# The last block of 128 rows made as two halves of 64 rows in a fused SASRec scoring kernel

**Profiler page.** One profiled execution on the slowest core, in us unless ns is written; L12 is line 12 of the kernel. 1 busy time (PEld: TensorE's weight loads), 2 busy tenths in 40 slices (PEclk: granted clock), 3 DMA queues, 4 the chain that ended last, 5 costly groups with the idle time before them and its releaser, 6 DMA issues.

```text
span 568.1 us, 16062 instructions
## 1 busy us (share of the span) xinstructions
PE 443.9 (78%) x6680; PEld 274.2 (48%) x6696; DVE 379.3 (67%) x987; ACT 323.0 (57%) x405; POOL 276.4 (49%) x262
## 2 busy tenths in 40 slices
PE   0013857798889879688989998949999999998773
PEld 0012447557456746656654565526654665443331
DVE  2735375999986898999997588846994766613000
ACT  0000512655652765565677666926786578787674
POOL 5777777777757787777778467700000000000000
PEclk9999965999895989999998999989999999999797
DMA  5536887865865767653278868972134246488698
GB/s 108 26 27 94 28 78 28 80 79 41 63 74 27 81 26 79 27 27 25 26 165 107 165 116 103 124 159 97 51 148 182 86 165 261 182 339 336 255 407 324
DMA packets 29111, 68.37 MB, mean 120 GB/s; under 512 B 8016, under 2 KB 12016, under 8 KB 29040
## 3 DMA queue, kind: packets, MB, share of 16 engines
q0 software_dynamic: 8192, 8.40, 35.8%
q1 hardware_dynamic: 20848, 58.95, 27.1%
HBM read 16.13 MB, written 51.20 MB: 119 GB/s over the span
## 4 chain that ended last, share of the span: by engine, by line
PE 36%; DVE 7%; ACT 5%; issue 5%; DMA 5%; ACTq 0%; DVEq 0%
PE dbl L1105 31%; PE dbl L1110 5%; DMA scores_out<-ost 5%; ACT ost L1007 2%; ACT FT L996 1%; ACT zq L862 1%; DVE fin L740 1%; DVE fin L742 0%; DVE fin L738 0%; DVE seq2T L607 0%; DVE seq L539 0%; DVE zq L598 0%; DVE seq L536 0%; DVE offs L547 0%; DVE st L613 0%
## 5 line engine op out<-in xcount | busy, mean ns | idle before, releaser
L384 POOL DMA_INDIRECT emb<-item_emb,idx x256 | 274.9, 1074 | 93.9 <-issue 90.8
L1007 ACT ACTIVATE ost<-dbl 128x1000 f32<-128x1000 f32 x100 | 99.2, 1003 | 34.2 <-PE dbl L1105 27.2
L1105 PE MATMUL dbl<-items,FT 64*128 64x500 f32 x400 | 108.3, 639 | 12.2 <-ACT ost L1007 5.1
L1110 PE MATMUL dbl<-ident,seq 128*128 128x128 f32 x256 | 38.7, 300 | 49.3 <-DVE seq L473 48.4
L1110 PEld LDWEIGHTS dbl<-ident,seq 128*128 128x128 f32 x256 | 31.4, 154 | 60.9 <-issue 36.9
L1105 PEld LDWEIGHTS dbl<-items,FT 64*128 64x128 f32 x400 | 34.5, 192 | 49.7 <-issue 41.5
L862 ACT ACTIVATE seqT<-dbl 128x1024 f32<-128x1024 f32 x16 | 16.4, 1024 | 52.7 <-PE dbl L1110 52.5
L862 ACT ACTIVATE KT<-dbl,vec 128x1024 f32<-128x1024 f32 x32 | 35.5, 1109 | 13.4 <-PE dbl L1105 13.4
L1105 PEld LDWEIGHTS dbl<-halves,xT 128*128 128x128 f32 x256 | 35.2, 220 | 15.1 <-issue 15.0
L467 DVE TENSOR_TENSOR seq<-emb,pos 128x1024 f32<-128x1024 f32 x16 | 19.6, 1226 | 31.5 <-DMA emb<-item_emb,idx 31.1
L1105 PE MATMUL dbl<-halves,xT 128*128 128x2 f32 x256 | 36.5, 273 | 2.7 <-DVE st L553 2.0
(11 more groups left out here) (169 smaller groups left out, 837.6 us busy)
## 6 DMA issues: line engine op xcount, KB each, us to landing
scores_out<-ost SPq DMA_DIRECT2D x100, 500.0 KB, 3.5
items<-items_t SPq DMA_DIRECT2D x25, 250.0 KB
emb<-item_emb,idx POOLq DMA_INDIRECT x256
zq<-tri_c SPq DMA_DIRECT2D x1, 384.0 KB, 3.0
wbd<-weights SPq DMA_DIRECT2D x2, 160.0 KB, 3.8
KT<-ids_tok SPq DMA_DIRECT2D x1, 128.0 KB, 2.0
KT<-ids_last SPq DMA_DIRECT2D x2, 64.0 KB, 2.5
ident<-ident_c SPq DMA_DIRECT2D x1, 64.0 KB, 2.2
```

Source lines behind the costliest of these rows:

```text
L384: pool.indirect_dma_start(out=emb[:, u, D * t:D * t + D], out_offset=None, in_=item_emb, in_offset=bass.IndirectOffsetOnAxis(ap=idx[:, col ...
L1007: act.activation(ost[:, q % OUTS, :, :], home["L", j][:, :].rearrange("p (h n) -> p h n", h=2)[:, :, 0:NB], ACT.Copy).then_inc(l_out, 1)
L1105: return pe.matmul(o, l, r, start=start, stop=True, skip_group_check=True)
L1110: last = pe.transpose(bank[:, P * j:P * j + P], src[:, P * j:P * j + P], ident[:, :])
```

**Old kernel.**

- median of 3 runs: 570.11 us (564.2 to 575.41)
- profiled execution: 569.87 us, span 568.1 us
- PE busy: 443.9 us (78%)
- DVE busy: 379.3 us (67%)
- ACT busy: 323.0 us (57%)
- POOL busy: 276.4 us (49%)
- written to HBM: 51.20 MB
- share of `PE dbl L1105` in the chain that ended last: 31%

**Computes.**

```python
seq = (item_emb[input_ids] + pos_emb[None]) * mask
for i in range(2):
    x = _layernorm(seq, ln1_g[i], ln1_b[i]); q = x
    x = _mha(q, seq, Wq[i], bq[i], Wk[i], bk[i], Wv[i], bv[i]) + q
    x = _layernorm(x, ln2_g[i], ln2_b[i]); res = x
    x = jax.nn.relu(x @ W1[i] + b1[i]) @ W2[i] + b2[i]
    seq = (x + res) * mask
seq_emb = _layernorm(seq, lnf_g, lnf_b)[:, -1, :]
return seq_emb @ out_item_emb.T          # 512 x 25000 float32, 51.2 MB
```

**Patch.** Blocks 0 to 2 stay as they are. The last block is split: step 6 and step 7 each run a final chain of their own (`ROUNDS`), on 32 columns instead of 64, and each makes the features of 64 rows. Each half's scores are 13 pieces: 12 of 64 rows x 2000 items, which fill a PSUM buffer of 128 x 1000 with four products of 64x64 weights (rows 0 to 63 of the buffer hold items chunk 2c, rows 64 to 127 chunk 2c+1), and one of 64 rows x 1000 items. A piece is evicted by one ScalarE instruction and stored by two DMAs of 64 rows. The pieces of step 6 (stage `M`) stand in body 10, one behind each unit of block 2 (stage `L`); those of step 7 are body 11. Body 12 has no products any more.

```diff
@@ order of PSUM buffers
-            ("seqT", 0, 0, 2), ("PT", 1, 1, 1), ("L", 0, 4, 0), ("centre", 0, 2, 3),
+            ("seqT", 0, 0, 2), ("PT", 1, 1, 1), ("L", 0, 4, 0), ("M", 0, 4, 1), ("centre", 0, 2, 3),
...
+        ROUNDS = {1: 0, 3: 1, 5: 2, 6: 3, 7: 4}
+        def width(i):
+
+            return FC if i < STEPS - 2 else LC
...
             if stage == "L":
-                return 1 <= i <= STEPS and (p < CH // 2 or i % 2 == 1)
-            return 0 <= i < STEPS and (stage not in FINAL or i % 2 == 1)
+                return i == STEPS - 1 or 1 <= i < STEPS - 1 and (p < CH // 2 or i % 2 == 1)
+            if stage == "M":
+                return i == STEPS - 2
+            return 0 <= i < STEPS and (stage not in FINAL or i in ROUNDS)
...
+        def place(stage, i, j):
+
+            if stage == "M" or i == STEPS - 1:
+                return STEPS - 2 + (stage == "L"), j, True
+            return (i - 1) // 2, (j if i % 2 else (CH + 1) // 2 + j), False
...
+        def features(i):
+
+            if i < STEPS - 2:
+                return FT[:, ROUNDS[i], :]
+            return FT[:, NT - 1, D * (i % 2):D * (i % 2) + D]
@@ stores
-            for q in range(NT * CH):
-                b, c = by_unit[q]
+            for q in range(UNITS):
+                b, c, half = by_unit[q]
+                slot = ost[:, q % OUTS, :, :].rearrange("p h n -> p (h n)")
                 sp.wait_ge(l_out, q + 1)
...
+                else:
+                    m = NC if c < CH // 2 else NB
+                    for e in range(2):
+                        sp.dma_start(out[D * b:D * b + D, 2 * NC * c + m * e:2 * NC * c + m * e + m],
+                                     slot[D * e:D * e + D, 0:m]).then_inc(l_st[q % OUTS], 16)
@@ final chain, on each of its engines
-                b = i // 2
+                if i not in ROUNDS:
+                    return
+                b, w = ROUNDS[i], width(i)
...
-                final(dve.tensor_scalar(fv, side[:, P:P + FC], EPS, None, ALU.add))
+                final(dve.tensor_scalar(fv[:, 0:w], side[:, P:P + w], EPS, None, ALU.add))
@@ products
+            def product(i, j, stage="L"):
+
+                if not runs(stage, j, i):
+                    return
+                q = unit[stage, i, j]
+                b, c, half = by_unit[q]
+                of = features(b if half else 2 * b + 1)
+                pe.wait_ge(f_act, (ROUNDS[b if half else 2 * b + 1] + 1) * NF_ACT)
+                for k in range(len(GROUPS)):
+                    pe.wait_ge(l_load[k], GROUPS[k] * 16)
+                free(pe, stage, i, j)
+                to = home[stage, j]
+                if not half:
+                    for h in range(2):
+                        mm(to[:, W * h:W * h + NB], of[D * h:D * h + D, :], items[D * h:D * h + D, c, :]).then_inc(l_mm, 1)
+                    return
+                if c == CH // 2:
+                    for h in range(2):
+                        mm(to[D * h:D * h + D, 0:NB], of[D * h:D * h + D, :],
+                           items[D * h:D * h + D, 2 * c, :]).then_inc(l_mm, 1)
+                    return
+                for e in range(2):
+                    for h in range(2):
+                        o = h ^ e
+                        last = mm(to[D * o:D * o + D, W * h:W * h + NB], of[D * h:D * h + D, :],
+                                  items[D * h:D * h + D, 2 * c + o, :])
+                        if e == 1:
+                            last.then_inc(l_mm, 1)
@@ body, after each product(n - 4, j) and drain(n - 4, j)
-                if 1 <= n - 4 <= STEPS:
+                if 0 < n - 4 < STEPS:
                     product(n - 4, 1)
+                    product(n - 4, 1, "M")
@@
-                if 0 < n - 3 < STEPS and (n - 3) % 2:
+                if 0 < n - 3 < STEPS:
                     final_sums(n - 3)
```

More of the change, by code:

```diff
@@ L292, in build, with columns @@
         }
+        ROUNDS = {1: 0, 3: 1, 5: 2, 6: 3, 7: 4}
+        assert STEPS == 8
+        def width(i):
+            return FC if i < STEPS - 2 else LC
+        def columns(i):
+            return slice((i + 1) * LC - width(i), (i + 1) * LC)
         home = {(stage, p): dbl[d] for stage, p, k, d in TURNS}
@@ L308, in build, with stored @@
                     holder[d] = stage, p, n - k
[L309 to L317, removed]
+                    if stage in "LM":
+                        unit[stage, n - k, p] = len(unit)
+        def place(stage, i, j):
+            if stage == "M" or i == STEPS - 1:
+                return STEPS - 2 + (stage == "L"), j, True
+            return (i - 1) // 2, (j if i % 2 else (CH + 1) // 2 + j), False
+        by_unit = {q: place(*key) for key, q in unit.items()}
+        UNITS = len(unit)
+        assert UNITS == (NT - 1) * CH + 2 * (CH // 2 + 1)
+        def stored(q):
+            return sum(32 if by_unit[r][2] else 16 for r in range(q % OUTS, q + 1, OUTS))
         def free(eng, stage, i, p):
@@ L703, in final_sums @@
             def final_sums(i):
[L704 to L705 removed]
+                if i not in ROUNDS:
+                    return
+                b, w = ROUNDS[i], width(i)
                 dve.wait_ge(f_pe, b * NF_PE + F_P1)
[L707 removed]
+                final(dve.tensor_scalar(fqm[:, 0:w], side[:, P:P + w], 0.0, None, ALU.not_equal))
                 settled()
[L709 removed]
+                final(dve.scalar_tensor_tensor(out=fza[:, 0:w], in0=side[:, P + FC:P + FC + w], scalar=v1(BV1), in1=fqm[:, 0:w],
                                                op0=ALU.add, op1=ALU.mult))
             def final_var(i):
[L713 removed]
+                if i not in ROUNDS:
+                    return
+                b, w = ROUNDS[i], width(i)
                 dve.wait_ge(f_pe, b * NF_PE + F_P3)
[L715 removed]
+                final(dve.tensor_scalar(fv[:, 0:w], side[:, P:P + w], EPS, None, ALU.add))
             def final_var2(i):
[L718 removed]
+                if i not in ROUNDS:
+                    return
+                b, w = ROUNDS[i], width(i)
                 dve.wait_ge(f_pe, b * NF_PE + F_P8)
[L720 removed]
+                final(dve.tensor_scalar(fv[:, 0:w], side[:, P:P + w], EPS, None, ALU.add))
             n_final = [0]
@@ L739, in final_root @@
                     settled()
-                    final(dve.scalar_tensor_tensor(out=ft, in0=ft, scalar=-0.5, in1=fy, op0=ALU.mult, op1=ALU.mult))
+                    final(dve.scalar_tensor_tensor(out=ft[:, 0:w], in0=ft[:, 0:w], scalar=-0.5, in1=fy[:, 0:w], op0=ALU.mult, op1=ALU.mult))
                     settled()
-                    final(dve.scalar_tensor_tensor(out=fy, in0=ft, scalar=1.5, in1=fy, op0=ALU.add, op1=ALU.mult))
+                    final(dve.scalar_tensor_tensor(out=fy[:, 0:w], in0=ft[:, 0:w], scalar=1.5, in1=fy[:, 0:w], op0=ALU.add, op1=ALU.mult))
@@ L743, in final_root @@
                     settled()
             def final_norm(i):
-                b = i // 2
-                final_root()
+                if i not in ROUNDS:
+                    return
+                b, w = ROUNDS[i], width(i)
+                final_root(w)
                 dve.wait_ge(f_act, b * NF_ACT + F_C)
-                final(dve.tensor_tensor(fzn, fzc, fy, ALU.mult))
+                final(dve.tensor_tensor(fzn[:, 0:w], fzc[:, 0:w], fy[:, 0:w], ALU.mult))
             def final_norm2(i):
-                b = i // 2
@@ L759, in final_out @@
+                b, w = ROUNDS[i], width(i)
                 dve.wait_ge(f_pe, b * NF_PE + F_P6)
-                final(dve.scalar_tensor_tensor(out=fzy, in0=side[:, P:P + FC], scalar=v1(B21), in1=fzx,
+                final(dve.scalar_tensor_tensor(out=fzy[:, 0:w], in0=side[:, P:P + w], scalar=v1(B21), in1=fzx[:, 0:w],
                                                op0=ALU.add, op1=ALU.add))
                 settled()
-                final(dve.tensor_tensor(fzy, fzy, mlast[:, b * FC:b * FC + FC], ALU.mult))
+                final(dve.tensor_tensor(fzy[:, 0:w], fzy[:, 0:w], mlast[:, columns(i)], ALU.mult))
@@ L786, in body @@
                     front_norm(n - 1, 0)
-                if 0 < n - 4 < STEPS and (n - 4) % 2:
+                if 0 < n - 4 < STEPS:
                     final_norm2(n - 4)
@@ L968, in final_centre @@
             def final_centre(i):
-                b = i // 2
+                if i not in ROUNDS:
+                    return
+                b, w = ROUNDS[i], width(i)
                 act.wait_ge(f_pe, b * NF_PE + F_P2)
-                act.activation(fzc, side[:, P:P + FC], ACT.Copy).then_inc(f_act, 1)
-                act.activation(fzs, side[:, P:P + FC], ACT.Square).then_inc(f_act, 1)
+                act.activation(fzc[:, 0:w], side[:, P:P + w], ACT.Copy).then_inc(f_act, 1)
+                act.activation(fzs[:, 0:w], side[:, P:P + w], ACT.Square).then_inc(f_act, 1)
@@ L974, in final_affine @@
             def final_affine(i):
-                act.wait_ge(f_dve, i // 2 * NF_DVE + F_ZN)
```

(135 more changed lines are left out.)

70 lines of the change are left out of this document (42 added, 28 removed), and 18 rows, old and new, of the table TURNS.

**Forecast.** The prediction took the kernel to be bound by writing scores, with a hole before it. Tail 20 us less, body 10 11 us more, body 9 about 2 us more: net 7 us less, 563 us, range 556.5 to 570 us.

**Effect.** Run time went up by 5.0%.

| | before | changed |
|---|---|---|
| median | 571.43 us (564.2 to 575.41, 4 runs) | 595.43 us (592.49 to 599.33, 4 runs) |
| ratio | | 1.0503, 95% interval 1.0348 to 1.0658 |
| profiled execution | 569.87 us, span 568.1 us | 597.72 us, span 595.9 us |

The kernel got 5% slower, where 563 us had been forecast. Executions of one kernel differ, and some are over 1.5% slower than its fastest: medians are of all of them, ratios leave the slower ones out, and stretches are compared from the end of body 8 on, as a profiled execution can be a slower one.

What follows compares the result with a forecast made beforehand.

Steps and rivals of the forecast that it cites:

- 25 units at the DMA's pace, "11 us more": Body 10 must make 25 units at 1.26 us of DMA or 1.11 us of TensorE each: some 32.5 us, 11 us more.
- two stores for a piece move the same bytes: Storing each piece by two stores was taken to move the same bytes; no extra time was put on it.
- the tail, 19.3 us: After the last features: 15.8 us of stores plus about 3.5 us, 20 us less than 39.3 us; restart shrinks, evictions still queued.
- body 9, "about 2 us": Body 9 (487 to 507.4 us) gets a final chain, with waits in program order: about 2 us more.
- the four products of 64x64 weights do overlap: In the pieces' matmuls, four 64x64 products overlap: eight 500-column instructions, about 1.2 us for a full piece.
- the named risk for "slower": Quadrant products overlap only in pairs: piece 2.2 us, body 10 about 46, tail 30; slower by over 2% had chance 0.07.

**Why the prediction was wrong.**

The forecast was 563 us, 7 us less than before; the kernel took 595.43 us, 5% more (ratio 1.0503, interval 1.0348 to 1.0658).

**The main cause: two faults in what the change brought along, about 13 us each.** One is a rotation of PSUM buffers that the new pieces broke, so that TensorE and ScalarE took turns; the other is that each piece was stored by two DMAs of 64 contiguous partitions. From the end of body 8 (where the features of block 2 are ready) to the end of the kernel, the kernel before took 81.2 us and the changed one 106.2 us. With the PSUM buffers of the new pieces put in strict rotation that stretch took 93.3 us; with one 128-row store for each piece instead of two of 64 rows, 92.8 us; with both, 81.4 us. Together they explain 24.8 of the 25.0 us. These are stretches of one profile each; the medians went from 595.43 us to 582.07, 582.24 and 572.98 us. The two kernels with 128-row stores move the same bytes but leave out the right places of the last block's scores.

- **Step that failed first: body 10 (which makes block 2's last 12 units and now the first half's 13 pieces) with 25 units at the DMA's pace, "11 us more".** From the first matmul of its unit 0 to the last features it took 55.6 us instead of 21.4, 34.2 us more. The step priced each unit by its busiest engine (1.26 us of DMA, 1.11 us of TensorE) and so assumed that the three PSUM buffers keep TensorE and ScalarE apart. They did up to unit 4. Units 5 to 11 are each given the buffer of the piece just before them, so each must wait for that piece's eviction: make two, evict two, start again, about 5.1 us for two. Two at the DMA's pace would have been 2.5 us. The clock fell while TensorE kept stopping: it was granted 0.99 up to unit 4 and 0.65 from there, and over body 10 the same 195 matmul instructions kept TensorE busy for 39.4 us; with the rotation put right the clock was 0.98 and they took 29.5 us. Two rounds of the alternation took 5.2 us each where the granted clock was 0.50 during their matmuls (1.2 GHz), and two took 3.4 us where it was 1.00 (2.4 GHz), the latter in the kernel with 128-row stores and the broken rotation. The buffer numbers stand in `TURNS`; reading them in the order of the program would have shown it. Apart from this, the sum was a microsecond off: 25 units at 1.26 us are 31.5 us, where it put 32.5. With both faults mended body 10 took 36.0 us, 14.6 us more than before.

- **Step that failed as badly: "two stores for a piece move the same bytes".** They do, but more slowly. With just the last block's stores of the kernel before split into partitions 0 to 63 and 64 to 127, its tail went from 39.3 to 51.7 us (249 GB/s) and the kernel to 581.72 us (ratio 1.0233, 1.0155 to 1.0311). The number of stores is not to blame. Split into even and odd partitions, the same two stores of 64 rows gave a tail of 40.1 us (ratio 1.0023, 0.9978 to 1.0068); split by columns, 41.1 us. So a DMA that reads one contiguous half of the partitions was the slower one. (It also writes consecutive output rows; no run held that apart.) With the rotation put right the DMA engines were 0.92 busy in body 10 and moved 308 GB/s; with whole stores as well they were 0.95 busy and moved 378 GB/s. The Trainium skill, page "SBUF — State Buffer", section "Door 1: The DMA port swizzle", says that partitions 0 to 63 reach only 8 of the 16 ports and 64 to 127 the other 8, and the section "Can I just issue two DMAs to hit both halves?" that two such transfers in flight hardly help each other. The trace agrees in direction (249 GB/s where whole stores gave 327 over the tail), and the even and odd partitions, which by that port map reach both groups, ran at 320 GB/s.

- **Step that was mis-sized: the tail, 19.3 us.** It took 27.9 us; with whole stores 22.7 to 23.1 us. The forecast gave 3.5 us to both ends of it, as evictions would still be queued when the features came. They were not. With both faults mended the first eviction began 1.6 us after the features were ready, with the DMA already empty, and the last bytes landed 4.4 us behind the last eviction, 6.0 us together.

- **What held: body 9, "about 2 us".** It got a final chain for step 6. Up to the first matmul of unit 0 of body 10 it took 22.7 us instead of 20.5, 2.2 us more, in the changed kernel and within 0.1 us in three variants of it.

- **What held too:** the four products of 64x64 weights do overlap. In the changed tail 40 such instructions (five pieces, of 579 to 630 ns for an instruction) took 4.42 us, 0.88 us a piece, less than the 1.2 us forecast. That was the named risk for "slower", with 587 us, and it did not come; the kernel ended slower for reasons not on the list.

- **Would the idea have paid with both faults mended?** In the one profile of that variant no: 2.2 us more in body 9 and 14.6 us more in body 10 stand against 16.6 us less in the tail, 0.2 us more in sum. Its four whole runs, 559.23 to 579.37 us, scatter too far to decide on a per cent (the kernel before took 564.96 to 573.32 us beside them), and it puts scores in wrong places, so the question stays open. Whether a cheaper chain in body 9 would leave a gain was not tried.

**What to carry to other kernels.**

When work is put between existing users of rotating buffers, write the buffer numbers down in program order and look for the same number twice in a row: a run of such neighbour pairs turns a pipeline of three buffers into a strict alternation, and the granted clock can fall with it (here from 0.99 to 0.65). Price a store by the partitions that it spans as well as by its bytes; if a tile must be stored in two parts, split it so that each part reaches across all partitions. And work that is moved off a tail is only worth what the body that takes it has to spare: here 12.5 units moved, and even at 378 GB/s that body gave back 14.6 of the 16.6 us.

**What the runs showed of the hardware.**

- A store of 64 contiguous partitions is slower than one of 64 interleaved partitions of the same size and row length: 25 units of 512 KB took a tail of 51.7 us against 40.1 us. Over the middle of the tail the interleaved ones moved 383 GB/s. The rows of the output that a store writes were contiguous or interleaved with the partitions.
- SP's issue of a store took 332 ns (median) for 128 rows when the kernel before stored its last block, and 598 to 802 ns for 64 rows. The shape is not all of it: between half stores, in body 10 with the rotation put right, whole stores took 332 to 1262 ns, median 870. The 598 ns cost nothing measurable when the rows were interleaved.
- TensorE, alternating with ScalarE in body 10, was granted 0.74 of full speed on average (0.99 up to 529 us, 0.65 from there) and its 500-column matmul instructions ranged from 579 to 1199 ns, the two levels of 2.4 and 1.2 GHz.
